# Cross-attention on eight cores: keys projected first, queries by pairs of groups, half of batch 0's stacks through DRAM, the result in three parts

## What was changed

- The first loads are x (both batches in one transfer), a quarter of wq, wk with the bias columns in the same tile, and batch 0's context; the other quarters of wq follow behind the mask. A quarter of wq is now the columns of one pair of groups (`wq_d[p]`, contiguous in DRAM), not one piece of the contraction.
- Queries are projected a pair of groups at a time (4 matmuls), keys of batch 0 right behind the first tile, and the remaining tiles between other work. The stacks hold pairs of groups ("units"): units 0 and 1 are made by matmuls, units 2 to 7 go through DRAM, the queries of all six in one round trip and the keys batch by batch.
- 14 warm products in place of 23; an Exp on a spare tile at ScalarE's start; VectorE clears all stacks at the start, where GpSimd cleared those of batch 1. Loads of 100 rows are padded to 112. `cn[0]` and `x` are loaded later.
- The turn of batch 1's x1 is in two halves, in two banks. The last product's result is added and stored in three parts (tiles 0 and 1, tile 2, tile 3) in place of two.
- The interleaving of rows, turns and copies is shifted by a few places on all three engines.

```diff
-        q_dr = nc.dram_tensor("q_dr", (3, HD, KVH, JL), F32, kind="Internal").ap()
-        k_dr = nc.dram_tensor("k_dr", (3, HD, KVH, SP2), F32, kind="Internal").ap()
...
+        q_dr = nc.dram_tensor("q_dr", (3, HD, 2, J, UNITS - NEAR, L), F32, kind="Internal").ap()
+        k_dr = nc.dram_tensor("k_dr", (B, 3, HD, PAIRS, 2, SP2), F32, kind="Internal").ap()
...
             def queries_out():
-                sp.wait_ge(qh_ok, 2)
-                sp.wait_ge(ql_ok, 2)
+                sp.wait_ge(qh_ok, PAIRS)
+                sp.wait_ge(ql_ok, PAIRS)
                 for slot, t in enumerate((q_h, q_l, q_h)):
-                    sp.dma_start(q_dr[slot].rearrange("d g c -> g d c"), t[:, 1, :].bitcast(F32)).then_inc(q_out, 16)
-            def keys_out():
-                sp.wait_ge(kh_ok, 2)
-                sp.wait_ge(kl_ok, 2)
+                    sp.dma_start(q_dr[slot].rearrange("d e j n l -> (d e j) n l"),
+                                 t[:, :, :, :].rearrange("p b n l -> p (b n) l")[:, NEAR:, :].bitcast(F32)).then_inc(q_out, 16)
+            def keys_out(b):
+                sp.wait_ge(kh_ok, b + 1)
+                sp.wait_ge(kl_ok, b + 1)
                 for slot, t in enumerate((k_h, k_h, k_l)):
-                    sp.dma_start(k_dr[slot].rearrange("d g c -> g d c"), t[:, 1, :].bitcast(F32)).then_inc(k_out, 16)
+                    sp.dma_start(k_dr[b, slot].rearrange("d n e c -> (d n e) c"), t[:, b, :].bitcast(F32)).then_inc(k_out[b], 16)
             def queries_in():
                 sp.wait_ge(st_pad, 3)
                 sp.wait_ge(q_out, 48)
                 for e in range(2):
-                    sp.dma_start(qs[1][e][STACK * e:STACK * e + SPLIT, :, :].bitcast(F32),
-                                 q_dr[:, :, e::2, :].rearrange("s d p c -> (s d) p c")).then_inc(st_in, 16)
-            def keys_in():
-                sp.wait_ge(k_out, 48)
+                    sp.dma_start(qs[STACK * e:STACK * e + SPLIT, :, NEAR:, :].bitcast(F32),
+                                 q_dr[:, :, e].rearrange("s d j n l -> (s d) j n l")).then_inc(qs_in, 16)
+            def keys_in(b):
+                if b == 0:
+                    sp.wait_ge(st_pad, 3)
+                sp.wait_ge(k_out[b], 48)
+                p0 = 0 if b else NEAR
                 for e in range(2):
-                    sp.dma_start(ks[1][STACK * e:STACK * e + SPLIT, :, :].bitcast(F32),
-                                 k_dr[:, :, e::2, :].rearrange("s d p c -> (s d) p c")).then_inc(st_in, 16)
-            def result_out(half):
-                sp.wait_ge(res_ok, half + 1)
-                sp.dma_start(out_d[:, :, 2 * half:2 * half + 2, :].rearrange("b p k l -> p b k l"),
-                             x_all[:, :, 2 * half:2 * half + 2, :]).then_inc(out_ok, 16)
-            sp.dma_start(xT[0], xT_d[0]).then_inc(x_in[0], 16)
-            sp.dma_start(xT[1], xT_d[1]).then_inc(x_in[1], 16)
-            sp.dma_start(wq[:, 0, :], wq_d[:, 0, :]).then_inc(wq_in[0], 16)
-            sp.dma_start(wq[:, 1, :], wq_d[:, 1, :]).then_inc(wq_in[1], 16)
-            sp.dma_start(wq[:, 2, :], wq_d[:, 2, :]).then_inc(wq_in[2], 16)
-            sp.dma_start(wq[:, 3, :], wq_d[:, 3, :]).then_inc(wq_in[3], 16)
-            sp.dma_start(cols[:, :], cols_d).then_inc(cols_in, 16)
-            sp.dma_start(wk[:, :, :], wk_d).then_inc(wk_in, 16)
-            sp.dma_start(cT[0][:, 0:2, :], ctxT_d[0, :, 0:2, :]).then_inc(cT0_in[0], 16)
-            sp.dma_start(cT[0][:, 2:4, :], ctxT_d[0, :, 2:4, :]).then_inc(cT0_in[1], 16)
+                    sp.dma_start(ks[e][STACK * e:STACK * e + SPLIT, PAIRS * b + p0:PAIRS * (b + 1), :].bitcast(F32),
+                                 k_dr[b, :, :, p0:, e].rearrange("s d n c -> (s d) n c")).then_inc(ks_in[b], 16)
+            def result_out(part):
+                sp.wait_ge(res_ok, part + 1)
+                ts = RESULT_PARTS[part]
+                sp.dma_start(out_d[:, :, ts, :].rearrange("b p k l -> p b k l"), x_all[:, :, ts, :]).then_inc(out_ok, 16)
+            sp.dma_start(x_all[:, :, :, :], xT_d).then_inc(x_in, 16)
+            sp.dma_start(wq[:, 0, :], wq_d[0]).then_inc(wq_in[0], 16)
+            sp.dma_start(wkc[:, :], wkc_d).then_inc(wk_in, 16)
+            sp.dma_start(cT[0][:, 0:2, :], ctxT_d[0, 0]).then_inc(cT0_in[0], 16)
+            sp.dma_start(cT[0][:, 2:4, :], ctxT_d[0, 1]).then_inc(cT0_in[1], 16)
             sp.dma_start(mask_n[0][:, :], mask_d[0]).then_inc(mn_in[0], 16)
-            sp.dma_start(cT[1][:, :, :], ctxT_d[1]).then_inc(cT1_in, 16)
+            sp.dma_start(wq[:, 1, :], wq_d[1]).then_inc(wq_in[1], 16)
+            sp.dma_start(wq[:, 2, :], wq_d[2]).then_inc(wq_in[2], 16)
+            sp.dma_start(wq[:, 3, :], wq_d[3]).then_inc(wq_in[3], 16)
+            sp.dma_start(cT[1][:, 0:2, :], ctxT_d[1, 0]).then_inc(cT1_in[0], 16)
+            sp.dma_start(cT[1][:, 2:4, :], ctxT_d[1, 1]).then_inc(cT1_in[1], 16)
             sp.dma_start(wv[:, :, :], wv_d).then_inc(wv_in, 16)
             sp.dma_start(bv_b[:, :], bv_d).then_inc(bv_in, 16)
-            sp.dma_start(xb[1][:, :], x_d[1]).then_inc(xn_in[1], 16)
-            sp.dma_start(xb[0][:, :], x_d[0]).then_inc(xn_in[0], 16)
+            keys_out(0)
             queries_out()
-            sp.dma_start(cn[0][:, :, :], ctx_d[0]).then_inc(cn_in[0], 16)
-            keys_out()
+            keys_in(0)
             queries_in()
-            keys_in()
+            keys_out(1)
+            keys_in(1)
             sp.dma_start(mask_n[1][:, :], mask_d[1]).then_inc(mn_in[1], 16)
+            sp.dma_start(xb_all[:, :, :], x_d).then_inc(xn_in, 16)
             sp.dma_start(wo[:, :, :], wo_d).then_inc(wo_in, 16)
             sp.dma_start(rows[:, :], rows_d).then_inc(rows_in, 16)
             sp.dma_start(w1["q"][:, :, :], w1q_d).then_inc(w1_in["q"], 16)
             sp.dma_start(w1["k"][:, :, :], w1k_d).then_inc(w1_in["k"], 16)
+            sp.dma_start(cn[0][:, :, :], ctx_d[0]).then_inc(cn_in[0], 16)
             sp.dma_start(cn[1][:, :, :], ctx_d[1]).then_inc(cn_in[1], 16)
             sp.dma_start(w1["v"][:, :, :], w1v_d).then_inc(w1_in["v"], 16)
             sp.dma_start(w1["o"][:, :, :], w1o_d).then_inc(w1_in["o"], 16)
-            result_out(0)
-            result_out(1)
-            sp.wait_ge(out_ok, 16 * B)
+            for part in range(3):
+                result_out(part)
+            sp.wait_ge(out_ok, 48)
...
-            def queries(k):
-                if k == 0:
-                    for b in range(B):
-                        pe.wait_ge(x_in[b], 16)
-                    for j in range(J):
-                        claim(j, qf_ok, B)
-                pe.wait_ge(wq_in[k], 16)
-                for j in range(J):
-                    mm = nc.tensor.matmul(ps[:, j, 0:B * L], wq[:, k, P * j:P * (j + 1)], x_all[:, :, k, :],
+            def queries(p):
+                if p == 0:
+                    pe.wait_ge(x_in, 16)
+                pe.wait_ge(wq_in[p], 16)
+                dst = claim(Q_BANKS[p], qf_ok, p + 1)
+                for k in range(KT):
+                    mm = nc.tensor.matmul(dst[:, 0:B * L], wq[:, p, P * k:P * (k + 1)], x_all[:, :, k, :],
                                           start=(k == 0), stop=(k == KT - 1))
-                if k == KT - 1:
-                    mm.then_inc(q_mm, 1)
+                mm.then_inc(q_mm, 1)
...
             def query_stack(p):
                 if p == 0:
-                    pe.wait_ge(sel_ok, 7)
-                    pe.wait_ge(qh_ok, 1)
-                    pe.wait_ge(ql_ok, 1)
-                dst = claim(QS_BANK[p % 2], qs_ok, 2 * (p + 1))
-                spread(dst[:, 0:JL], "qh", "ql", p, q_h, q_l).then_inc(sq_mm, 1)
+                    pe.wait_ge(sel_ok, 5)
+                pe.wait_ge(ql_ok, p + 1)
+                dst = claim(QS_BANK[p], qs_ok, p + 1)
+                for j in range(J):
+                    nc.tensor.matmul(tokens(dst, j), sel_q["qh"][:, j, :, :, :].rearrange("p e s d -> p (e s d)"),
+                                     q_h[:, 0, p, :], start=True, stop=False)
+                    mm = nc.tensor.matmul(tokens(dst, j), sel_q["ql"][:, j, :, :, :].rearrange("p e s d -> p (e s d)"),
+                                          q_l[:, 0, p, :], start=False, stop=True)
+                mm.then_inc(sq_mm, 1)
             def key_stack(p):
                 if p == 0:
+                    pe.wait_ge(sel_ok, 6)
                     pe.wait_ge(kh_ok, 1)
                     pe.wait_ge(kl_ok, 1)
-                dst = claim(KS_BANK[p % 2], ks_ok, p + 1)
-                spread(dst[:, 0:SP2], "kh", "kl", p, k_h, k_l).then_inc(sk_mm, 1)
+                dst = claim(KS_BANK, ks_ok, 2 * (p + 1))
+                nc.tensor.matmul(dst[:, 0:SP2], sel_k["kh"][:, p, :, :, :].rearrange("p e s d -> p (e s d)"), k_h[:, 0, :],
+                                 start=True, stop=False)
+                nc.tensor.matmul(dst[:, 0:SP2], sel_k["kl"][:, p, :, :, :].rearrange("p e s d -> p (e s d)"), k_l[:, 0, :],
```

(285 more changed lines are left out.)

259 lines of the change are left out of this document (124 added, 135 removed).

## The computation

```python
# layer 0: x (16, 100, 512), ctx (16, 361, 512), 32 query heads of 16, 8 key groups
q = x @ Wq + bq; k = ctx @ Wk + bk; v = ctx @ Wv + bv
scores = einsum('bkgld,bksd->bkgls', q, k) / 4 + mask
out = einsum('bkgls,bksd->bkgld', softmax(scores), v)
x = layernorm(out @ Wo + bo + x) * gamma + beta
# layer 1: one head of 512, all weights 512 x 512
q = x @ w_q.T; k = ctx @ w_k.T; v = ctx @ w_v.T
p = softmax(q @ k.T / sqrt(512))
x = x + alpha * (p @ v) @ w_o.T
```

## Baseline

| what | value |
|---|---|
| time, median of 2 runs | 126.38 us (125.74 to 127.02) |
| profiled execution: its time, span | 124.69 us, 122.9 us |
| spans of the 8 cores | 121.4 to 122.9 us |
| granted clock, all cores | 1.0 |
| PE, DVE, ACT, POOL busy | 111.1, 65.9, 57.2, 16.1 us |
| DMA | 14.54 MB, 5631 packets |

### One profiled run, no edit

The page is one execution under the profiler, slowest core; times in us unless marked ns, Lnnn a source line. Parts: engine busy times, 40 slices in busy tenths (PEclk is TensorE's granted clock), DMA queues, the critical chain, the costliest instruction groups (busy, mean ns, idle before and its releaser), DMA issues.

```text
span 122.9 us, 2152 instructions; the slowest of 8 cores (121.4 to 122.9 us)
## 1 busy us (share of the span) xinstructions
PE 111.1 (90%) x773; PEld 85.6 (70%) x773; DVE 65.9 (54%) x200; ACT 57.2 (47%) x125; POOL 16.1 (13%) x30
## 2 busy tenths in 40 slices
PE   5977997999999997998999979999899998999890
PEld 1427965699997575546677466748698967898880
DVE  5400079999869678969969881616602223000111
ACT  4000043789899999999999963000010313101000
POOL 7500089100000021070000200001200000000000
PEclk9999999999999999999999999999999999999999
DMA  3789964830674999999740000000000000000021
GB/s 84 101 240 383 283 212 117 251 119 10 130 208 122 185 356 256 303 421 395 228 173 3 0 0 5 0 0 5 0 0 0 0 0 5 0 0 0 0 67 67
DMA packets 5631, 14.54 MB, mean 118 GB/s; under 512 B 642, under 2 KB 3274, under 8 KB 4982
## 3 DMA queue, kind: packets, MB, share of 16 engines
q1 hardware_dynamic: 5622, 14.41, 39.0%
HBM read 12.83 MB, written 1.58 MB: 117 GB/s over the span
## 4 chain that ended last, share of the span: by engine, by line
PE 45%; issue 18%; DMA 18%; DVE 10%; SPq 3%; POOL 2%; ACT 1%; POOLq 1%; DVEq 0%; ACTq 0%
PE ps L462 9%; DMA wq<-in_wq 7%; PE ps L414 6%; DMA mask_n<-in_mask 6%; DMA k_dr<-k_l 6%; DVE sc L674 5%; PE ps L270 5%; PE ps L450 5%; PE ps L429 4%; PE ps L347 4%; PE ps L283 3%; PE ps L334 3%; PE ps L375 2%; PE ps L365 2%; DVE qs L636 1%
## 5 line engine op out<-in xcount | busy, mean ns | idle before, releaser
L882 ACT ACTIVATE sc<-sc,nmx 100x361 f32<-100x361 f32 x64 | 34.7, 607 | 1.1 <-DVE nmx L674 1.0
L674 DVE CUSTOM_DVE_ANT_0 sc<-ps,mask_n 100x361 f32<-100x361 f32 x64 | 30.5, 530 | 4.0 <-PE ps L334 1.4
L347 PE MATMUL ps<-ident,sc 100*128 100x100 f32 x192 | 22.9, 251 | 1.5 <-ACT pr L876 1.3
L347 PEld LDWEIGHTS ps<-ident,sc 100*128 100x128 f32 x192 | 19.1, 140 | 6.7 <-issue 3.6
L334 PE MATMUL ps<-ks,qs 128*100 128x362 f32 x64 | 22.1, 396 | 0.9 <-DVE nmx L674 0.6
L876 ACT ACTIVATE pr<-ps 128x400 f32<-128x400 f32 x40 | 19.1, 506 | 1.8 <-PE ps L347 1.6
L334 PEld LDWEIGHTS ps<-ks,qs 128*100 128x100 f32 x64 | 9.7, 166 | 5.4 <-DVE nmx L674 3.9
L365 PE MATMUL ps<-pr,va 128*32 128x400 f32 (+1 forms) x96 | 8.9, 503 | 0.0
L259 PE MATMUL ps<-warm 128*128 128x512 bf16 x23 | 6.9, 472 | 1.4 <-DVE warm L774 1.4
L887 ACT ACTIVATE q_all<-ps 128x200 f32<-128x200 f32 x1 | 0.3, 338 | 16.7 <-PE ps L414 16.7
L414 PEld LDWEIGHTS ps<-x_all,w1q 128*128 128x128 f32 x64 | 7.4, 192 | 1.0 <-issue 0.7
(11 more groups left out here) (83 smaller groups left out, 134.0 us busy)
## 6 DMA issues: line engine op xcount, KB each, us to landing
cn<-in_ctx SPq DMA_DIRECT2D x2, 768.0 KB, 13.3
wq<-in_wq SPq DMA_DIRECT2D x4, 256.0 KB, 8.4
wo<-in_wo SPq DMA_DIRECT2D x1, 1024.0 KB, 9.7
w1q<-in_w1q SPq DMA_DIRECT2D x1, 1024.0 KB, 15.0
w1k<-in_w1k SPq DMA_DIRECT2D x1, 1024.0 KB, 17.1
w1v<-in_w1v SPq DMA_DIRECT2D x1, 1024.0 KB, 20.9
w1o<-in_w1o SPq DMA_DIRECT2D x1, 1024.0 KB, 23.2
cT<-in_ctxT SPq DMA_DIRECT2D x2, 362.0 KB, 8.0
```

The source lines that it names most:

```text
L347: mm = nc.tensor.matmul(tokens(dst, j), sc[:, (J * g + j) % SC_SLOTS, P * c:P * (c + 1)], ident[0:L, 0:L], is_transpose=True, start=True, ...
L674: V.tensor_tensor_reduce(out=sc[:, i % SC_SLOTS, 0:S], in0=ps[0:L, HEAD_BANKS[i % len(HEAD_BANKS)], 0:S], in1=mask_n[b][:, :], scale=1.0, ...
L882: A.activation(t, t, ACT.Exp, bias=nmx[:, i:i + 1], scale=-1.0).then_inc(ex_ok, 1)
```

## On the chip

Run time went up by 1.9%.

| | before | after |
|---|---|---|
| median, us | 127.7 (10 runs) | 130.2 (11 runs) |
| ratio of the compared runs | 1 | 1.0189, 95% interval 1.0114 to 1.0265 |
| profiled execution: its time, span, us | 124.69, 122.9 | 129.86, 128.1 |
| mean granted clock of the 8 cores | 1.0 | 0.957 to 0.986 |
| DVE, ACT busy, us | 65.9, 57.2 | 69.1, 57.9 |

What follows compares the result with a forecast made beforehand. Two supplies were taken to bound the changed stretch: the first loads up to 22.49 us, then a full ScalarE to about 73; TensorE carries the tail. The sum was 126.4 - 3.8 - 0.8 = 121.8 us, range 118.8 to 124.8.

Steps and rivals of the forecast that it cites:

- The first step that failed: Before row 16: it waits on the DRAM round trips, at about 31 us; with the mask, about 3 us of gain lost.
- the stores were put at 18.5 us: On the new queue: three query stores issue only after the fourth query tile, at about 18.5 us.
- the keys' products begin at about 10.5 us: At the start: keys need 1.28 MB in place of 2.04 MB, so their product starts at about 10.5 us, formerly 15.53.
- The first maximum at 16 us: At row 0: the first row maximum comes at about 16 us in place of 22.49, 6.5 us earlier.
- The second step that failed: From the first maximum to the end: of 6.5 us gained, about 3 are lost as waits, 3.5 to 4 stay.
- the 53.8 us of the prediction: From 22.49 to about 73 us: ScalarE full, with 64 exponentials (34.7 us) and 40 copies (19.1 us).
- The queue's order: Before batch 1: its mask is issued behind the DRAM round trips on the same queue, so not all 6.5 us remain.
- Some 3 us earlier: Batch 1's mask: lands some 3 us earlier than the old kernel's 45.3 us, not 6.5 us earlier.
- The end: At the tail: one-tile last residual, smaller last store and second x1 turn in halves save together 0.8 us.
- The rival: Added query stores hold row 16 and mask, and TensorE's clock falls: 127.5 us; slower by over 2% given 0.04.
- The lower clock, its second half: In the rival: TensorE falls to its lower clock in a gap after 14 warm products, helping eat the whole gain.

## Looking back

### Why the prediction was wrong

The forecast was 121.8 us (118.8 to 124.8), faster at 0.80. Measured: 130.2 us against 127.7, ratio 1.0189 (1.0114 to 1.0265).

**The main cause.** A row is one head's scores; rows 16 to 31 are the second half of the first batch. The stacks of these rows now went through DRAM, their queries in one trip with all of the second batch's, and row 16 had to wait for that trip. On the slowest core the query stores were issued from 23.7 us, the loads from 29.4, and the last landed at 39.1; TensorE stood idle 5.9 us, and row 16 started at 39.8 us where it used to start at 33.4. Of these 6.4 us 5.2 were left at row 32, and the span grew by 5.2 us (122.9 to 128.1; the medians, where the old kernel's scatter more, by 2.5). With only that half of the stacks made by matmuls again, row 16 started at 34.9 us without a wait and the kernel took 125.6 us, its ratio to the old one 1.0039 (0.9966 to 1.0112); a kernel with the trip, measured beside it, took 129.6 us. Freeing row 16 alone was not enough: with the queries of rows 16 to 31 sent ahead in a trip of their own, a third of the bytes, row 16 started at 31.6 us without a wait, but the kernel took 128.2 us, ratio 1.0228 (1.0098 to 1.0358), because TensorE then stood 4.6 us in front of row 32, for the second batch's keys in the same queue, and the second batch's mask came 1.7 us after them. It is the chain of trips in one queue that costs the time, first at row 16 and behind it at row 32.

**The first step that failed** is the one on row 16: "Row 16 waits on the same trips, at about 31 us", priced with the mask at "about 3 us". Its product came at 39.1 us, 8.1 us later: 5.2 us because the stores were put at 18.5 us and were issued at 23.7, and 2.9 us because the trip took 15.4 us in place of 12.5. The start: the fourth query tile stands on TensorE behind the second batch's keys (at 20.8 us) and its split behind row 1 on VectorE. On the six cores whose clock did not fall in front of row 0 the stores were issued at 21.5 to 22.1 us, so some 2 us of the 5.2 are the lower clock's and the rest is the order of the work. The length: the loads were not priced by their bytes. Over the eight cores the later of the two 450 KB loads landed 7.7 to 9.4 us after its issue (mean 8.3), where the old kernel's 300 KB took 6.8 to 8.0 (mean 7.4). The second batch's key stores beside them are not the reason: held back until the loads had landed, they left these at 7.5 to 9.1 us. The Trainium skill, "DMA: Bandwidth & Descriptors", section "Anatomy of one DMA — SWDGE (gpsimd) path", has a fixed 2.0 us and the bytes over 436 GB/s for the software path; by that the two loads (0.92 MB) would be an estimated 4.1 us here, on another path. The trace says 7.7 to 9.4, and the measurement decides.

**The start.** The step that the keys' products begin at about 10.5 us was right (10.1 us). The first maximum at 16 us was not: it came at 19.9 on the slowest core and at 17.8 to 18.3 on the six cores whose clock stayed up. Between keys and first row TensorE also did 16 query products (2.94 us). On the two slowest cores the eight rows of key products took 4.1 and 4.3 us, because the granted clock was 0.50 (1.2 GHz) from 12 to 14 us, after TensorE had stood idle for 2.65 and 2.32 us behind its first query tile. With 23 warm products in place of 14 the same products took 2.60 us at a granted clock of 1.00. The Trainium skill, "TensorE: Matmul & The Clock Gate", section "Part 1: The HAM clock gate", states that the default is the gated clock and that activity releases it; the trace agrees, with 0.50 again from 36 to 42 us, late in the wait for row 16 and in the first work behind it, and 1.00 from 42 us on.

**The second step that failed** is that 3.5 to 4 us of the first row's lead stay. Even with the wait for the trip gone nothing was won. In ratios to the old kernel the forecast is 0.964, the kernel without the wait has 1.004, and those with it 1.019 and 1.033 (23 warm products): about half of the miss is the trip, the rest is this step. The prediction took the first maximum's lead as a lead of all rows and ScalarE as the one engine that is full behind it. ScalarE was full (46.0 of the 47.5 us from 22.5 to 70; the 53.8 us of the prediction count overlapping instructions twice), but so was TensorE, which it left out. The stretches of the old kernel say so, with TensorE in the first number behind the length and ScalarE in the fourth:

```profile
22.50:30.00 7.50, 7.39 (x52) 6.32 (x51) 7.35 (x27) 7.08 (x16) 0.00 (x0) 1.00 0.36 126
30.00:40.00 10.00, 9.97 (x95) 9.11 (x97) 8.50 (x33) 9.54 (x21) 0.00 (x0) 1.00 0.62 145
```

From 22.5 to 40 us TensorE had 0.1 us to spare. A query tile moved from in front of row 0 to behind it pushes the rows back by its own length: the projections are moved, not removed. In the changed kernel the lead was down from 2.6 us at row 0 to 0.2 at row 1 (22.7 against 22.9), since the second batch's keys and the fourth query tile stand between the two. With all of the first batch by matmuls, where no row waited, row 0 was 4.0 us earlier than in the old kernel and row 15 was 1.1 us later, with TensorE busy 11.8 of the 12 us from 22 to 34. With half of the value projection left out of that kernel, row 15 came 1.3 us earlier by the medians of the eight cores, so TensorE did hold these rows; ScalarE, then busy 11.6 of the 12 us, was next. The work had also grown, by the stacks' half copies: ScalarE's busy time with all of the first batch by matmuls is 60.0 us against 57.2 in the old kernel.

**The queue's order.** That one queue passes a wait on to what stands behind it was right. In the changed kernel SyncE stood 9.9 us for the second batch's key stores, and the mask behind them was issued at 43.3 us in place of 38.4. "Some 3 us earlier" for its landing was wrong in sign: it was negated from 49.0 us in place of 45.4. It did not matter there, since row 32 came at 51.8 for the sake of row 16. Once row 16 was freed, VectorE stood 6.0 us for it in front of row 32; with the mask moved ahead of all trips, row 32 came only 1.0 us earlier by the medians of the eight cores (47.1 against 48.1), because the second batch's keys came just as late.

**The end** was forecast 0.8 us shorter. From the second batch's output projection to the end it is 42.4 us in place of 42.7: 0.3 us, of which the last residual gives 0.2. The halves of x1 leave no trace, as score products stand on TensorE between them and the next product.

**The rival** in the prediction named the mechanism that came (added query stores that hold row 16 and the mask), with 127.5 us, 1.1 us over the time before; it cost more, 1.9%. The lower clock, its second half, was seen in front of row 0 on two of the eight cores, but it is not the cause: with 23 warm products it was gone, the kernel took 130.4 us, ratio 1.0332 (1.0142 to 1.0522), and row 16 still waited 5.0 us. Behind row 16's wait the clock was low on every core; what that part costs was not measured by itself.

What stays open: how much of the 4.8 us of the query stores is bytes and how much latency; why the old kernel's compared runs moved by some 2 us from one series of runs to the next, as much as the gap between the kernels; and what row 32 would do with the second batch's key stores ahead of the query stores; that order wasn't tried.

### What to carry to other kernels

Before data is sent round through DRAM, write down the time at which its last producer runs, add the store and the load at the times that transfers of that size show in the trace, on all cores, and compare the sum with the time at which the first consumer is due; one large trip makes its first consumer wait for its last byte. An earlier first row is a gain only if every engine that is full behind it has less to do: list them all, and check the second and the fifteenth row, not the first. Where several waits end together, freeing one shows the next; here three stood in line (queries, keys and mask of one queue). And before a difference between two single cores is given a cause, look at the other cores of both profiles: a load that was 1.7 us shorter on one core was 0.3 us shorter on average.

### What the runs showed of the hardware

- Loads of stacks from DRAM, two issued together, from issue to the later landing, over the eight cores of a profile: 300 KB each took 6.8 to 8.0 us in the old kernel and 5.4 to 8.0 with all of batch 0 by matmuls; 450 KB each took 7.7 to 9.4 us in the changed kernel, and 7.5 to 9.1 with no key stores beside them.
- The third of three key stores of 181 KB took 3.6 to 7.6 us over the eight cores when the query loads had landed, and 8.4 to 11.4 us when issued right behind the query loads of 0.92 MB.
- In the changed kernel TensorE's idle times of 2.32 and 2.65 us in front of the keys were followed by a granted clock of 0.50, on two cores; on the other six, with no single idle time over 1.8 us, it stayed at 1.00. With the trip in two, 2.10 and 2.43 us were followed by 0.50 on two cores, and 2.02 and 2.17 us left it at 1.00 on two others. In the wait of 5.9 us for row 16 it fell to 0.50 at about 35 us and stayed there until about 42 us, and eight value products behind the wait took 1.91 us in place of 1.05.
